# Relative bias by distance, in the projection phase, stored in rows of 128 and read back skewed

### Which function is being tuned?

```python
def _L1_attn_ref(x, w_qkv, w_proj, b_proj, rpe_q_table, rpe_k_table, rpe_v_table):
    ...
    q, k, v = (qkv[0] * scale, qkv[1], qkv[2])          # 16 heads of 16
    attn = jnp.einsum('bhid,bhjd->bhij', q, k)
    rp = _rp_bucket(N)                                  # clip(j - i, -31, 31) + 31
    idx = rp[None, None]
    qL = jnp.einsum('bhid,hdm->bhim', q, rpe_k_table)   # m: 63 distances
    attn = attn + jnp.take_along_axis(qL, idx, axis=-1)
    kL = jnp.einsum('bhjd,hdm->bhjm', k * scale, rpe_q_table)
    attn = attn + jnp.swapaxes(jnp.take_along_axis(kL, idx, axis=-1), 2, 3)
    attn = jax.nn.softmax(attn, axis=-1)
    ...
def _L0_attn_ref(...):
    local = _local_window_attn(Q, K, V)                 # windows of 64
    ...
    lsc = jnp.einsum('bhsd,bhnd->bhsn', GQ, GK) / np.sqrt(LAT_HD)   # 64 latents
    ...
```

### What does the change do?

The relative tables are kept by head and by all 63 distances (64 columns) in place of 128. While the projection phase runs, eighteen units (`relative`, `unit_out`) multiply 128 queries or keys of eight heads by them, 3 matmuls of 512 columns each; ScalarE widens each row to 128 values and `write_unit` stores it, by query to `a1_by_query`, by key to `a1_by_key`. `load_bias` reads both with a row pitch one short, so that rows come out shifted against each other: `Gx` by query, `Hx` by key and turned. In the attention phase both are added to the scores, by two sets of f32 matmuls. `Bias` is gone. Queries and keys are stored by head with their three parts together and so loaded in fewer transfers, in part before the projection phase ends. In the windowed attention the latent scores now follow the fourth group of local scores.

```diff
             for j in range(LAST_V):
                 evacuate(j)
+            act.wait_ge(s["pj_d"], dves(GATE_JOB))
+            nc.scalar.activation(gt[:, :, :, :], gt[:, :, :, :], ACT.Exp, scale=-1.0).then_inc(s["gexp"], 1)
             for g in range(2):
                 latent_top_row(g)
-            act.wait_ge(s["pj_d"], dves(GATE_JOB))
-            nc.scalar.activation(gt[:, :, :, :], gt[:, :, :, :], ACT.Exp, scale=-1.0).then_inc(s["gexp"], 1)
             top_row(0)
             for n in range(NST):
...
                     pool_rows()
-            latent_top(0)
             evacuate(GATE_JOB)
-            latent_top(1)
-            split_latent()
             for n in range(NJ):
                 top(n)
+                if n == 3:
+                    latent_top(0)
+                    latent_top(1)
+                    split_latent()
                 if n % 4 == 3:
                     split_top(n // 4)
             dve.wait_ge(s["gexp"], 1)
...
-                    if n == 0:
-                        pe.wait_ge(s["lmax"], 3 + a)
-                    elif n == 1:
+                    if n == 1:
                         pe.wait_ge(s["pj_a"], acts(LAST_V - 1))
                         pe.wait_ge(s["pj_d"], dves(GATE_JOB))
+                    if n == 4:
+                        pe.wait_ge(s["lmax"], 1 + a)
+                    if n == 5:
+                        pe.wait_ge(s["lmax"], 3 + a)
                         if a == 1:
                             pe.wait_ge(s["lTe"], 2)
-                    else:
+                    if n in (2, 3) or n >= 6:
                         pe.wait_ge(s["smax"], 2 * n - 3 + a)
...
-                    if g == 1 and c % 2 == 0:
-                        pe.wait_ge(s["lmax"], 1 + c // 2)
-                    mm(R[:, c, :], lkeyed[0:32, 0, 0:P], later[:, 4 * g:4 * g + 4, :, :].rearrange("p t e n -> p (t e n)"), start=True,
+                    if c % 2 == 0:
+                        pe.wait_ge(s["smax"], 2 * (2 + g) + 1 + c // 2)
+                    mm(bank[:, c, :], lkeyed[0:32, 0, 0:P], later[:, 4 * g:4 * g + 4, :, :].rearrange("p t e n -> p (t e n)"), start=True,
                        stop=False, skip_group_check=True)
                 for c in range(4):
                     for tt in range(4):
-                        ins = mm(R[:, c, tt * P:tt * P + P], GQ4[:, c, (4 * g + tt) * P:(4 * g + tt) * P + P],
+                        ins = mm(bank[:, c, tt * P:tt * P + P], GQ4[:, c, (4 * g + tt) * P:(4 * g + tt) * P + P],
...
                 turn(g4)
             pe.wait_ge(s["made"], L.made)
             pe.wait_ge(s["w_in"], L.NWIN)
-            for j in range(GATE_JOB):
+            for j in range(LAST_V):
                 project(j)
-            latent_scores(0)
-            project(GATE_JOB)
-            project(GATE_JOB + 1)
-            latent_scores(1)
-            project(GATE_JOB + 2)
-            project(GATE_JOB + 3)
             for n in range(NJ):
                 scores(n)
-                if n == 0:
+                if n == 3:
+                    latent_scores(0)
+                    latent_scores(1)
+                if n == 4:
                     turn_latent_tops()
             for n in range(NST + 2):
...
 NQT = TPB // 2
 SQ = NQT * P
-YW = 128
+YW = 64
+RW = 128
+NRU = 18
 KQ = 70
 PADW = 32 + S + 32
 VW = HD + 1
...
         rvd = sb("rvd", [P, NH, HD])
-        QKD = nc.dram_tensor("a1_qk", [4, D, S], F16, kind="Internal").ap()
+        QD = nc.dram_tensor("a1_queries", [NH, 3 * HD, SQ], F16, kind="Internal").ap()
+        KD_ = nc.dram_tensor("a1_keys", [NH, 3 * HD, S], F16, kind="Internal").ap()
         END = nc.dram_tensor("a1_ends", [2, 2, 32, S], F16, kind="Internal").ap()
-        GD = nc.dram_tensor("a1_bias", [NH, 2, SQ // 2, BW], F32, kind="Internal").ap()
+        RQ = nc.dram_tensor("a1_by_query", [P, NGRP, NQT, 4, RW], F32, kind="Internal").ap()
+        RK = nc.dram_tensor("a1_by_key", [SQ + 64, NH, RW], F32, kind="Internal").ap()
         PW = nc.dram_tensor("a1_band", [SQ, NH, GW], F32, kind="Internal").ap()
         VD = nc.dram_tensor("a1_values", [PADW, NH, VW], F32, kind="Internal").ap()
         CST = nc.dram_tensor("a1_consts", [2, 7, CW], F16, kind="Internal").ap()
+        B = AttendBuffers(nc, ctx, QD, KD_, RQ, RK, END, CST)
         with ExitStack() as parts:
             psb = lambda n, sh, d=F32: parts.enter_context(nc.sbuf_tensor(f"a1_{n}", sh, d))
...
-                rel_project(nc, G, A, QH, QL, KH, KL, QKD, END, VD, CST, L)
+                rel_project(nc, G, A, QH, QL, KH, KL, END, VD, CST, L, B)
                 G.live.extend(L.s.values())
                 turn_over(nc, G)
-            bias = Bias(nc, G, parts, QH, QL, KH, KL, tabs, GD)
-        rel_attend(nc, G, A, wpT, BDv, rvd, QKD, END, GD, PW, VD, CST, bias)
+        rel_attend(nc, G, A, wpT, BDv, rvd, PW, VD, B)
+        G.live.extend(B.s.values())
+
+
...
+    def load_bias(self, sp, n):
+        row, own = NH * RW, NH * NQT * RW
+        for w in range(4):
+            sp.dma_start(self.Gx[n % 2][32 * w:32 * w + 32, :, :, :].rearrange("p i c x -> p (i c) x"),
+                         bass.AP(self.RQ.tensor, 32 * w * own + 4 * NQT * n * RW + 31,
+                                 [[own - 1, 32], [RW, 4 * NQT], [1, BW]])).then_inc(self.s[f"g_in{n % 2}"], 16)
+        for c in range(4):
+            sp.dma_start(self.Hx[n % 2][:, c, :, :],
+                         bass.AP(self.RK.tensor, (4 * n + c) * RW + RW - 33,
+                                 [[row - 1, BW], [32 * row, 4 * NQT], [1, 32]])).then_inc(self.s[f"g_in{n % 2}"], 16)
 
 
...
+        def unit(u):
+            if u >= 16:
+                return 1, u - 16, NQT
+            return u // 4 % 2, u // 8, u % 4
+
+        def rows_of(u):
+            return 64 if u >= 16 else P
+
+        def u_slot(u):
+            return u % 2 if u < 16 else 17 - u
+
+        def e_slot(n):
+            return n
+
+        def strip_of(u):
+            return Rt[0:rows_of(u), u if u < 16 else u - 12, :, :]
 
         def parts_of(n):
             return range(4) if n == 0 else range(2, 4)
...
+            def write_unit(u):
+                x, m, j = unit(u)
+                if x:
+                    dst = B.RK[P * j:P * j + rows_of(u), 8 * m:8 * m + 8, :].rearrange("p (n c) y -> p n (c y)", n=2)
+                else:
+                    dst = B.RQ[:, 2 * m:2 * m + 2, j, :, :].rearrange("p n c y -> p n (c y)")
+                sp.wait_ge(s["Rev"], u + 1)
...
+            for u in range(8):
+                write_unit(u)
+            write_values(0)
+            for u in range(8, 16):
+                write_unit(u)
+            write_ends(0)
+            sp.wait_ge(s["Qlo"], parts_done(1, 3))
+            write_keys(1)
+            for u in range(16, NRU):
+                write_unit(u)
+            write_ends(1)
+            sp.wait_ge(s["q_out"], 16 * 18)
             sp.wait_ge(s["e_out"], 16 * 6)
+            B.load_keys(sp, 0)
+            write_values(1)
+            sp.wait_ge(s["r_out1"], 16 * 9)
             sp.wait_ge(s["v_out"], 16 * NC)
             sp.wait_ge(s["pad_out"], 16 * 2)
...
+            def unit_out(u):
+                x, m, j = unit(u)
+                rows = rows_of(u)
+                own, far, last = (slice(31, 95), slice(0, 31), 0) if x else (slice(32, 96), slice(96, RW), YW - 1)
+                bank = psE[0:rows, u_slot(u), :].rearrange("p (h y) -> p h y", y=YW)
+                if u == 0:
+                    act.wait_ge(s["zeros"], 4)
+                if u >= 16:
+                    act.wait_ge(s[f"r_out{u - 12}"], 16)
+                act.wait_ge(s["R"], u + 1)
+                nc.scalar.activation(strip_of(u)[:, :, far], bank[:, :, last:last + 1].to_broadcast([rows, 8, far.stop - far.start]),
+                                     ACT.Copy)
+                nc.scalar.activation(strip_of(u)[:, :, own], bank, ACT.Copy).then_inc(s["Rev"], 1)
+
             nc.scalar.activation(sd[:, :], G.mv[:, :, 1], ACT.Sqrt, bias=G.eps[:, 0:1]).then_inc(s["sd"], 1)
             turned(0)
-            for n in range(NC):
...
             act.wait_ge(s["own"], 1)
             nc.scalar.activation(G.xo[:, 0:2, :], psT[:, 0, :].rearrange("p (t d) -> p t d", d=D), ACT.Copy
                                  ).then_inc(s["own_out"], 1)
+            act.wait_ge(s["r_out0"], 16 * 7)
+            act.wait_ge(s["r_out4"], 16)
+            act.wait_ge(s["r_out5"], 16)
+            B.load_bias(act, 0)
+            act.wait_ge(s["q_out"], 16 * 18)
+            act.wait_ge(s["e_out"], 16 * 6)
+            B.load_queries(act, 0)
 
         @block.vector
...
+            def relative(u):
+                x, m, j = unit(u)
+                hi, lo, th, tl = (KH, KL, TKH, TKL) if x else (QH, QL, TQH, TQL)
+                rows = slice(P * j, P * j + rows_of(u))
+                if u in (0, 4, 8, 12, 16, 17):
+                    pe.wait_ge(s["Qlo"], parts_done(u // 16, 2 * x + m))
+                if u == 4:
```

(154 more changed lines are left out.)

248 lines of the change are left out of this document (71 added, 177 removed).

### What does the profiler show before the change?

One profiled execution on the slowest core, in us unless ns is written; L12 is line 12 of the kernel. 1 busy time (PEld: TensorE's weight loads), 2 busy tenths in 40 slices (PEclk: granted clock), 3 DMA queues, 4 the chain that ended last, 5 costly groups with the idle time before them and its releaser, 6 DMA issues. The chain is left out here.

```text
span 505.0 us, 14245 instructions; the slowest of 8 cores (492.7 to 505.0 us)
## 1 busy us (share of the span) xinstructions
PE 406.4 (80%) x6006; PEld 268.4 (53%) x6006; DVE 328.1 (65%) x562; ACT 226.0 (45%) x342; POOL 138.1 (27%) x216
## 2 busy tenths in 40 slices
PE   1998395876999698844699999978499989998964
PEld 0765252633467455433566898955255455554442
DVE  3687873479756777988576441479567868871044
ACT  2788142021653276632122405023267667778822
POOL 2034381000000049510731320005532455344000
PEclk9999789799999979967599999966659989999985
DMA  7700049900300050000024346478540563512001
GB/s 198 215 8 2 0 65 132 129 12 1 85 4 3 1 183 2 0 1 1 7 86 143 95 104 148 114 167 224 153 106 34 146 157 105 140 38 75 3 0 42
DMA packets 50730, 39.51 MB, mean 78 GB/s; under 512 B 29830, under 2 KB 47084, under 8 KB 50604
## 3 DMA queue, kind: packets, MB, share of 16 engines
q1 hardware_dynamic: 49388, 32.33, 29.5%
q0 software_dynamic: 1280, 6.29, 3.2%
HBM read 20.37 MB, written 12.93 MB: 66 GB/s over the span
## 5 line engine op out<-in xcount | busy, mean ns | idle before, releaser
L2402 DVE TENSOR_REDUCE a1c_nm<-a1c_S 128x1 f32<-128x1024 f32 x58 | 68.8, 1217 | 14.1 <-PE a1c_S L2456 14.0
L2329 ACT ACTIVATE a1c_PT<-a1c_ST 128x1024 f32<-128x1024 f32 x51 | 52.2, 1023 | 11.3 <-PE a1c_ST L2456 11.2
L1964 DVE TENSOR_TENSOR a1b_G<-a1b_k,a1b_G 64x512 f32<-64x512 f32 x24 | 16.5, 689 | 32.7 <-PE a1b_k L1973 32.7
L2347 ACT ACTIVATE a1c_Pb<-a1c_S,a1c_nm 128x192 f32<-128x192 f32 (+1 forms) x58 | 24.0, 416 | 27.7 <-DVE a1c_nm L2402 27.7
L2273 POOL DMA_DIRECT2D a_band<-a1c_Pb x16 | 9.1, 566 | 95.8 <-ACT a1c_Pb L2347 95.7
L374 DVE TENSOR_TENSOR f_hlo<-f_h,f_hhi 128x512 f16<-128x512 f32 x32 | 29.4, 924 | 8.4 <-ACT f_hhi L235 8.2
L2282 POOL TENSOR_TENSOR a1c_lt<-a1c_lt 128x256 f32<-128x256 f32 (+5 forms) x56 | 31.7, 566 | 4.4
L2392 DVE COPY a1c_PbT<-a1c_T 96x512 f32<-96x512 f32 x32 | 21.9, 684 | 14.9 <-PE a1c_T L2488 14.8
L1612 POOL TENSOR_SCALAR a1p_edged<-a1p_edged 128x256 f32<-128x256 f32 x1 | 0.8, 847 | 106.4 <-DMA a1p_blk<-in_blk_dram 106.4
L229 ACT ACTIVATE f_h<-f_psH,b,a 128x512 f32<-128x512 f32 x32 | 24.8, 774 | 10.1 <-PE f_psH L410 10.1
L2456 PE MATMUL a1c_S<-a1c_KR,a1c_Q 54*32 54x512 f16 (+14 forms) x434 | 27.0, 379 | 2.3 <-ACT a1c_Pb L2347 2.3
(11 more groups left out here) (375 smaller groups left out, 1061.9 us busy)
## 6 DMA issues: line engine op xcount, KB each, us to landing
a_band<-a1c_Pb POOLq DMA_DIRECT2D x16, 384.0 KB, 3.4
a_bias<-a1b_G SPq DMA_DIRECT2D x8, 384.0 KB, 5.8
a1c_Dt<-a_band SPq DMA_DIRECT2D x16, 126.0 KB, 3.0
a1c_Q<-a_qk SPq DMA_DIRECT2D x24, 64.0 KB
a1c_KL<-a_qk SPq DMA_DIRECT2D x24, 64.0 KB
a1c_KR<-a_qk SPq DMA_DIRECT2D x24, 64.0 KB
a1c_Gx<-a_bias SPq DMA_DIRECT2D x16, 96.0 KB, 2.6
a1c_Gx<-a_bias SPq DMA_DIRECT2D x16, 80.0 KB, 2.6
```

What stands on the lines that cost most here:

```text
L2329: nc.scalar.activation(PT[:, q % 8, :, :], place(q), ACT.Exp).then_inc(s["exp"], 1)
L2347: nc.scalar.activation(Pb[:, band_slot(t), w0:GW], own_scores(t)[:, I * P - 32 + w0:I * P - 32 + GW], ACT.Exp, bias=nm[:, n % 2, col:col + ...
L2402: nc.vector.tensor_reduce(nm[:, n % 2, col:col + 1], own_scores(t), AX.X, ALU.max, negate=True).then_inc(s["max"], 1)
```

### How long did it take before?

| what | us |
|---|---|
| time, median of 3 runs | 506.31 (506.12 to 506.94) |
| the profiled execution, its own time | 506.95 |
| its span, slowest core (core 5) | 505.0 |
| span of the other cores | 492.7 to 500.9 |
| projection phase begins (ScalarE L1776) | 241.8 |
| bias stage, first eviction (ScalarE L1952) | 276.8 |
| bias stage, last sum (VectorE L1964) begins | 329.5 |
| first scores of the attention phase (TensorE L2456) | 330.8 |
| TensorE busy, 380 to 480 | 93.1 of 100 |
| TensorE busy and granted clock, 340 to 352 | 10.83 of 12, 0.59 |
| TensorE busy and granted clock, 284 to 306 | 22.00 of 22, 1.00 |
| busiest slices of the DMA engines, 241 to 360 | 246 to 251 GB/s |

### What did the forecast say?

The prediction weighed the removed 54 us TensorE stage against strip transfers, the larger added cost, and doubled bias matmuls on a TensorE 93% busy from 380 to 480 us: 506 - 10 + 10 - 6 gives 500 us, range 486 to 513.

### Faster or slower?

The kernel now needs 5.6% more time.

The kernel became slower: 534.53 us (median of 4 runs, 531.35 to 536.09) against 506.62 us for the kernel before on the same chip; the ratio is 1.056, 95% interval 1.05 to 1.0619. The profiled execution has a span of 532.5 us on its slowest core, against 505.0. In some executions of a kernel, pairs of cores are granted a lower mean clock (0.76 to 0.81) than the others (0.83 and above) and take longer, so executions or cores of the second kind are compared with each other wherever there are enough.

The account below looks back on a forecast made before the run.

Parts of the forecast that it names:

- The latent scores of the first attention layer: First attention layer: local-window scores go ahead of them, removing TensorE's 6.3 us wait for gathered latent queries; minus 6 us.
- The removed stage of small matmuls: Between projection and attention phases, 276 to 330.8 us: 54 us go; first scores near 317 to 325 us, minus 10.
- ScalarE's 18 us of evictions: Eighteen units of three matmuls, two ScalarE copies each: 18 us, of which 13 to 15 us lengthen the projection phase.
- the strips' way through memory: Before the first scores: 8.9 MB of strips at 250 GB/s, written from 260 to about 303 us, then loaded skewed.
- The first skewed load: After strip writing, about 303 us: 2,048 packets of 384 bytes and 6,144 of 128, perhaps 30 ns each, 15 to 23 us.
- A second set of bias matmuls: Attention phase: 0.3 to 0.45 us a tile, 20 to 28 us over 64 tiles, about 10 reaching the end.
- The strongest way to slower: 128-byte packets at 46 ns or worse, first scores no earlier, doubled bias matmuls 15 us: 514 us; slower had chance 0.28.
- Transfers inside the attention phase: Attention phase: the prediction's sum has no term for them.

### Why was the prediction wrong?

The prediction was 500 us, between 486 and 513, faster; the kernel took 534.53 us. Its single steps:

- The latent scores of the first attention layer, moved behind the local ones, would save 6 us. They saved 5.4: the relative attention's projection phase began at 236.4 in place of 241.8 us, and the wait of 6.3 us for the gathered queries was gone.
- The removed stage of small matmuls (54 us) against ScalarE's 18 us of evictions and the strips' way through memory would bring the first scores forward by 10 us. Counted from the start of the projection phase, the first scores came 8.1 us earlier (317.31 in place of 330.80 us) and the first row maximum 7.1. This step held, by errors that offset each other. ScalarE's last copy of the projection phase came 51.3 us after its start in place of 31.0, where 13 to 15 us of lengthening had been counted. The first skewed load was issued at 296 us, as forecast when the earlier start is taken into account (about 303, less 5.4). Its packets took 22 ns each, where 30 had been assumed; but its issue, which was not in the sum, held ScalarE's queue for 14.6 us, with the queries' loads behind it.
- A second set of bias matmuls would cost 0.3 to 0.45 us a tile, of which 10 us reach the end. This step failed. It took the price of a set from the kernel before, where the set has the row tiling of the scores around it, and charged it for sets of 32 and 96 rows. The stretch between first and last row maximum grew from 122.6 to 163.0 us, by 40.4. The strongest way to slower in the prediction had 15 us for it. (That way adds up to 515 us, 506 less 6 plus 15, and not to the 514 given.)
- Transfers inside the attention phase stood at nothing. With the bias loads of the third and fourth group of heads cut to a sixteenth, that phase gave back 7.4 us.

The main cause is the form of the matmuls, not their number. The score matmuls contract over 54 rows in one half of the array; the kernel before added its bias in 64 rows of one half, so scores of the next tile ran beside it, and two tiles took 0.96 us. The change contracts over 32 rows for the share by query and over 96 for the share by key. The weight loads of these two sets stood behind 31.3 us of idle time for which the profile names no other engine (2.7 us ahead of the one set before), and the same two tiles took 1.95 us. With both sets brought to 64 rows, as many matmuls, columns and loads, though not the right bias, the kernel took 518.35 us, 16.2 less than 534.53. With the kernel before made to issue its set twice, as many f32 matmuls as the changed kernel has, it took 509.92 us, only 3.3 more than the 506.58 beside it. So a second set is nearly free in the form of its neighbours, and dear in another. At the full clock and behind all large loads the difference is clean: the last eleven pairs of tiles took 42.1 us before, 44.4 with its set twice, 44.2 in the changed kernel with 64 rows, and 52.8 with the change. Both sets matter, the 96 rows most: with the set by query alone put into 64 rows these eleven took 50.2 us and the kernel 530.33, and with the set by key left out 44.4, the kernel 513.8 to 516.7.

The Trainium skill states, on the page TensorEngine Tiling (Array Packing), in Tiling Modes under Key Properties: "Changing tiling mode (not just tile) drains the TensorE". The trace fits that: ahead of the set of 32 rows its weight loads stand still for 0.21 us at the full clock and 0.42 at half of it, and the idle time ahead of both sets' weight loads is the 31.3 us above. By the same list, different tiles of one mode work in parallel, and that too is what the kernel before shows. How much of the loss is the emptying and how much the lost neighbourship of two halves was not separated, since each edit changed both; and a set in 64 rows also writes only the columns of the half whose rows it uses, as the scores do, which the sets of 32 and 96 rows do not.

The second part of the loss was not in the sum at all: transfers inside the attention phase. The bias loads of later groups keep the sync queue for 10 us, the loads of the diagonals stand behind them, and TensorE waited 6.2 us at once for them. With these loads cut to a sixteenth for the last two groups, the stretch from the first to the last copy of the turned bands shrank by 7.4 us on core 2 (157.0 to 149.6), and with both sets in 64 rows by 15.7 on core 5 (146.7 to 131.0). The two causes hide each other: a faster TensorE arrives earlier at a load that comes no sooner. On core 5 the stretch grew by 34.6 us (121.3 to 155.9). The two causes together account for 24.9 of it (155.9 to 131.0), 6.4 are the second set itself, as the kernel before with its set twice shows (127.7), and 3.3 are left; by medians of the eight cores these are 36.5, 25.1, 5.4 and 6.0. One interval near the first group's end, 11.5 us in place of 8.0 on core 5, has what is left. In it TensorE waits 7.3 us in place of 3.8 for a transfer of row maxima, issued 6.2 us after they were ready; ahead of it on the sync queue stand the second group's bias loads, which no run cut down. That they are the reason is argued from this order, not shown.

The clock is not the main cause. In the changed kernel it was at the lower of its two levels from the start of the attention phase until past 375 us, behind 25.5 us without work for TensorE. But in the kernel before, where the removed stage had kept TensorE at work at 1.00, it fell to 0.50 as well, within 6 us of the attention phase's start, and came back for good at 368 to 377 us. At 0.50 in all of them, on core 2, an interval between two copies of turned bands took 2.9 us before, 3.3 before with its set twice, 3.3 in the changed kernel with 64 rows, and 4.0 to 5.0 with the change; and the 52.8 against 44.2 us above are at the full clock. What the lower level adds to the price of the form was not isolated.

### What carries over to other kernels?

Before a matmul is put between others, compare its rows of contraction with theirs, and not only its columns: cost a set in another row tiling by the gap that it opens ahead of its weight loads and by the neighbours that it keeps from running beside it. A price read from a row of the profile ("0.3 us a set") holds only for the form in that row. And where loads are made larger, look at what is issued behind them on the same queue: the price shows up as a wait for an innocent load.

### What was not expected of the hardware?

- A second set of bias matmuls in 64 rows, in each of 64 tiles, cost 3.3 us (509.92 against 506.58), in a phase that showed TensorE 93% busy: a busy engine could still take work in.
- Packets of 128 and 384 bytes took 22 ns each on their queue, on average; the issue of four loads with 1,536 packets each took 12.62 us on ScalarE's queue and 7.2 to 8.2 on the sync queue. The four on ScalarE's queue landed a median of 11.3 us after their issue, so the issue was as long as the transfer.
- While strips in runs of 2 and 4 KB were stored, 263 to 294 us, the slices moved 253 to 372 GB/s, above the 250 that the kernel before had shown.
- TensorE's clock fell from 1.00 to 0.50 in the kernel before where a stage of 128-row matmuls that kept it busy gave way to the attention phase, in which it was busy too (15.15 of 16 us on core 2).
